# Order of work within a turn of a pipelined cross-attention stage, changed on three engines

**Trace summary.** The page is one execution under the profiler, slowest core; times in us unless marked ns, Lnnn a source line. Parts: engine busy times, 40 slices in busy tenths (PEclk is TensorE's granted clock), DMA queues, the critical chain, the costliest instruction groups (busy, mean ns, idle before and its releaser), DMA issues. The chain is left out here.

```text
span 1395.1 us, 30717 instructions
## 1 busy us (share of the span) xinstructions
PE 1159.6 (83%) x10016; PEld 826.1 (59%) x10047; DVE 869.4 (62%) x2238; ACT 834.8 (60%) x1849; POOL 578.7 (41%) x799
## 2 busy tenths in 40 slices
PE   3788799987999999999998989877778579649835
PEld 1465567665555555555555666656667466449822
DVE  3688578877566666666664777766888462127612
ACT  3666466665777777777765566536786464127513
POOL 2233354343222222222222444435655336757742
PEclk9899999999999999999999999988998759869978
DMA  9900000000000000000000000000000001124342
GB/s 309 103 19 1 8 17 11 11 11 2 1 0 0 0 0 0 0 0 0 0 0 5 2 0 0 0 9 13 12 15 11 1 0 45 54 78 106 104 155 61
DMA packets 55545, 40.65 MB, mean 29 GB/s; under 512 B 14432, under 2 KB 50016, under 8 KB 55344
## 3 DMA queue, kind: packets, MB, share of 16 engines
q1 hardware_dynamic: 50096, 27.42, 9.7%
q0 software_dynamic: 4512, 9.32, 2.1%
q10 hardware_dynamic: 864, 3.02, 0.6%
HBM read 23.21 MB, written 16.53 MB: 28 GB/s over the span
## 5 line engine op out<-in xcount | busy, mean ns | idle before, releaser
L1239 ACT ACTIVATE sm_hidden<-sm_p_h 128x1024 f32<-128x1024 f32 x128 | 124.2, 1023 | 105.4 <-PE sm_p_h L1332 103.7
L1342 PE MATMUL sm_p_g<-sm_hidden,sm_combine_t 128*64 128x512 f32 x512 | 124.1, 605 | 0.7 <-ACT sm_hidden L1239 0.7
L950 DVE TENSOR_REDUCE at_neg_max<-at_p_s 128x16 f32<-128x1024 f32 x64 | 78.4, 1224 | 41.8 <-PE at_p_s L794 41.6
L2503 POOL DMA_INDIRECT results<-ex_y_out,ex_x_in x77 | 75.6, 982 | 32.4 <-issue 18.2
L723 POOL TENSOR_TENSOR at_centred<-at_tail_total,at_tail_moments 128x256 f32<-128x256 f32 x32 | 19.6, 613 | 164.7 <-DVE at_tail_moments L110 164.7
L956 DVE TENSOR_TENSOR at_shifted<-at_p_s,at_neg_max 128x1024 f32<-128x1024 f32 x64 | 78.4, 1225 | 6.7
L910 ACT ACTIVATE at_probs_t<-at_p_pt 128x512 f32<-128x512 f32 x128 | 69.4, 594 | 22.0 <-PE at_p_pt L805 21.2
L1145 POOL TENSOR_TENSOR sm_rnorm<-sm_floor_ssq,minus_half 128x1 f32<-128x1 f32 x32 | 17.6, 549 | 156.4 <-DVE sm_floor_ssq L1419 156.4
L706 POOL TENSOR_TENSOR at_spread_k<-at_k_t,pack 128x1024 f32<-128x1024 f32 x32 | 60.6, 1893 | 47.3 <-ACT at_k_t L885 47.3
L794 PE MATMUL at_p_s<-at_spread_k,at_spread_q 64*128 64x256 f32 x512 | 76.1, 418 | 0.0
L2495 POOL DMA_INDIRECT sorted_rows<-ex_rows,ex_place x64 | 62.5, 976 | 25.5 <-issue 19.2
(11 more groups left out here) (338 smaller groups left out, 3403.3 us busy)
## 6 DMA issues: line engine op xcount, KB each, us to landing
ex_x_in<-sorted_rows SPq DMA_DIRECT2D x77, 65.0 KB, 1.8
sorted_rows<-zeros SPq DMA_DIRECT2D x1, 4966.5 KB, 40.9
ew<-w SPq DMA_DIRECT2D x1, 2048.0 KB, 13.9
at_c_in<-ctx SPq DMA_DIRECT2D x16, 128.0 KB
cr_c_in<-ctx SPq DMA_DIRECT2D x16, 128.0 KB, 2.1
ex_rows<-results SPq DMA_DIRECT2D x4, 512.0 KB, 8.2
ex_rows<-results ACTq DMA_DIRECT2D x4, 512.0 KB, 8.6
out<-X SPq DMA_DIRECT2D x8, 256.0 KB, 2.3
```

Of the source, the lines that this page charges most:

```text
L950: nc.vector.tensor_reduce(neg_max[:, p, :], p_s[p][:, :, :, :, :].rearrange("p h b j k -> p (h b j) k"), AX_X, ALU.max, negate=True).then_ ...
L1239: nc.scalar.activation(hidden[:, c, :, :].rearrange("p b h -> p (b h)"), p_h[c % 2][:, :, :].rearrange("p b h -> p (b h)"), ACT.Gelu).then ...
L1342: last = pe.matmul(p_g[rows(b), :], combine_t[:, par, c, rows(b)], hidden[:, c, b, :], start=(c == 0), stop=(c == C - 1))
L2503: nc.gpsimd.indirect_dma_start(out=results, out_offset=bass.IndirectOffsetOnAxis(ap=x_in[:, s, D + 1:D + 2].bitcast(I32), axis=0), in_=y_o ...
```

**Starting point.**

- time, median of 3: 1390.54 us (1390.48 to 1392.22)
- profiled execution, its own time: 1396.88 us
- its span in the trace: 1395.1 us
- granted TensorE clock, mean of the span: 0.928
- PE busy: 1159.6 us, 83%
- DVE busy: 869.4 us, 62%
- ACT busy: 834.8 us, 60%
- POOL busy: 578.7 us, 41%
- cross stage: first and last copy of turned probabilities (16 of them): 960.2 and 1103.7 us

**Computes.**

```python
xn = layernorm(x, ln_x_g, ln_x_b)
ln = layernorm(latents, ln_l_g, ln_l_b)
q = ln @ W_q
kv = jnp.concatenate([xn @ W_kv, ln @ W_kv], axis=1)
k, v = (kv[..., :INNER], kv[..., INNER:])
q, k, v = (to_heads(q), to_heads(k), to_heads(v))      # 2 heads of 64
qn = rmsnorm(q, q_gamma) * SCALE
kn = rmsnorm(k, k_gamma)
sim = jnp.einsum('bhid,bhjd->bhij', qn, kn)
sim = jnp.where(full_mask[:, None, None, :], sim, neg)
attn = jax.nn.softmax(sim.astype(jnp.float32), axis=-1).astype(sim.dtype)
out = jnp.einsum('bhij,bhjd->bhid', attn, v)
return out.transpose(0, 2, 1, 3).reshape(b, nl, INNER) @ W_out + b_out
```

**Modification.** Three engines each swap two neighbouring steps of a turn of the cross stage. No instruction is added or removed.

```diff
@@ tensor
         def turn(t, par, one, two, three, four):
+            if one:
+                qk_transposes(t + 1, t + 2 if two else t + 1)
             if two:
                 project_heads(t + 2, par)
-            if one:
-                qk_transposes(t + 1, t + 2 if two else t + 1)
             weigh(t)
@@ scalar
         def turn(t, par, one, two, three, four):
+            if one:
+                spread(t + 1)
             if two:
                 square(t + 2)
-            if one:
-                spread(t + 1)
             if one:
                 place_values(t + 1, 1 - par)
@@ vector
         def turn(t, par, one, two, three, four, behind=True):
+            copy_probs(t)
             if two:
                 head_norms(t + 2)
-            copy_probs(t)
             if behind:
```

**After the run.** Change in run time: -0.55%.

The changed kernel takes 1383.95 us (median of 9 runs, 1380.70 to 1387.71) beside 1390.54 us for the kernel before on the same chip. The kernel before has nine runs as well here, 1387.17 to 1396.75 us. The ratio, formed over all runs, is 0.9945, with a 95% interval of 0.9927 to 0.9963: 0.55% faster. The two medians lie 6.6 us apart.

What follows compares the result with a forecast made beforehand. It took no engine as full in the cross stage, a turn being a ring of waits with DVE nearest to full at full clock. 8 x 0.25 - 7 x 0.6 = -2.2 us gave about 1388 us, range 1382 to 1395.

Steps and rivals of the forecast that it cites:

- Which waits go: Cross stage: ACT's squares stop waiting for head projections (0.68 us a turn), PE's scores for the keys (1.3 us each).
- ACT loses 0.6 us of idle time a turn: Cross stage, ACT: it can begin right behind its exponentials, losing about 0.6 us of idle time a turn.
- What is added on DVE: Cross stage, DVE: the sum of squares (1.07 us) behind the copy makes a 9.14 us ring, about 9.25 with release.
- A full-clock turn loses 0.25 us: Cross stage: DVE's new ring, about 9.25 us against some 9.0 before, costs each full-clock turn 0.25 us.
- A reduced-clock turn gains 0.6 us: Cross stage: turns at the reduced clock, with PE's scores and mixing in a row behind ACT, gain 0.6 us each.
- Eight turns at the full clock and seven below: Cross stage: about eight turns lose 0.25 us each and seven gain 0.6 us each, -2.2 us together.
- the large term: Cross stage: the 7 x 0.6 us gain of the reduced-clock turns in the sum of -2.2 us.
- The danger it named, DVE's ring in all turns: Cross stage: DVE's ring binds all sixteen turns and its sum awaits later squares, 0.3 us a turn; kernel 1395 us.

**Why the prediction was right, and which of its terms was off.**

**The main cause, in one sentence.** The kernel became 0.55% faster because the granted clock no longer falls to its lower level, for most of 3.8 us at a time, behind PE's wait for ACT's keys in front of the scores, a wait that the swaps took away, and not because a turn is shorter at the full clock. With the old order on all engines, and PE merely kept at work during that wait, the kernel took 1382.18 us, 0.9941 of before, against 0.9945 (1383.95 us) for the change; the mean clock of the stage's middle rose from 0.91 to 1.00 in both.

**Which waits go: right.** The prediction took away ACT's wait for the head projections and PE's wait for the keys. Both are gone from the trace (8.2 us over 12 turns and 16.7 us over 13 turns before), and the scores now begin 0.8 us behind the start of the turned probabilities, where they began 1.9 to 2.2 us behind it.

**ACT loses 0.6 us of idle time a turn: wrong at the full clock.** The idle time moved instead. ACT now waits 1.4 us a turn for the turned inputs, which PE makes late because DVE's normalised inputs are late. In 110 us of the stage at the full clock ACT is idle for 20.9 us with the changed order, and for 19.2 us with the old order and PE kept at work.

**What is added on DVE: right.** It said that the sum of squares, moved behind the copy, closes a ring of copy, sum, normalisations, reciprocal, POOL's product and turned probabilities, of 9.14 us without and about 9.25 with a release. The turns measured 9.15 us on average, and one followed step by step 9.29.

**A full-clock turn loses 0.25 us: nearly right.** It went from 8.95 us to 9.15, so it lost 0.20. With PE kept at work, so that the clock stayed full, the turn was 8.94 us in the old order and 9.04 with DVE's swap alone: that swap is 0.10 of the loss.

**A reduced-clock turn gains 0.6 us: the term that was too small.** The prediction saw that such a turn puts scores and mixing in a row behind ACT, and it priced the order with seven turns left at the reduced clock. But that clock was not a condition given from outside: it went with the order, and it was back at 1.00 once PE was kept at work in that wait. Such turns went from 10.20 us to 9.15, a gain of 1.05. The prediction didn't ask what PE did just before each dip; the timeline before the change showed 0.63 us of work, 1.48 us idle, then the dip. It could not have been sure from that, as some turns had the same wait and no dip.

**Eight turns at the full clock and seven below: slightly off.** In the trace before, all fifteen turns hold nine dips, and the middle twelve are five turns without and seven with one. So the sum is 5 x 0.20 - 7 x 1.05 = -6.35 us; the twelve turns' own difference is 12 x (9.68 - 9.11) = 6.8 us. The medians differ by 6.6 us, but that this agrees is in part chance: the traced execution of before was 6.3 us slower than its median, and the two traced spans differ by 10.2 us. The prediction had -2.2 us and 1388 us. Its direction was the right one, for a gain whose main cause, the clock, is not in its sum: the large term stood for ACT's idle time and was little more than half the size measured. That the range held the result is in part luck, as it was wide enough (1382 to 1395 us) to hold no change at all.

**The danger it named, DVE's ring in all turns:** it does bind in the turn that was followed, and all middle turns have its length, but the whole order costs 0.20 us a full-clock turn and not 0.3, and it was outweighed. With the DVE swap left out of the change, so that DVE waited 1.8 us a turn for squares that ACT now makes later, the kernel took 1395.26 us, 1.0014 of before (0.9994 to 1.0034). The swap on DVE alone took 1389.81 us, 0.9978 (0.9957 to 0.9998), a part of the gain at most. So neither half gives the gain by itself: the swaps on PE and ACT alone moved PE's wait from the scores to the mixing, 1.6 us a turn, and the clock dipped behind that.

**What stays open** is why a wait of PE brings a dip in one place and not in another (below). What the changed order would be worth at a reduced clock was not measured either, since no middle turn of it ran at one. And one execution of each kernel was traced, so how the number of dips varies from run to run is not known; the mean clock of the whole span alone went from 0.923 to 0.938 between the runs of the kernel before.

**What to carry to other kernels.**

When turns of one loop come in two lengths, look at the granted clock in fine stretches and at what PE did just before each dip, before pricing any reordering: what the wait costs is not its own length alone but also the slower matmuls behind it, here 10.20 us for a turn with a dip against 8.95 for one with a wait and no dip. To learn whether the clock or the order is at work, fill the wait with harmless matmuls into a tile that is about to be overwritten, with the order left alone; here that one edit gave the whole gain (0.9941 of before, against 0.9945 for the three swaps). Look, too, at where the traced execution lies among the timed ones before counting dips in it. And price a swap for the engine nearest to full, too: moving the sum behind the copy cost 0.10 us a turn, which showed only once the clock no longer hid it.

**What the runs showed of the hardware that was not expected.**

- Behind a wait of only 1.48 us in front of the scores, with 0.63 us of matmuls and a wait of 0.23 us ahead of it, the granted clock went from 2.4 to 1.2 GHz for most of 3.8 us; PE worked without a break through that stretch (3.80 of 3.80 us). With matmuls put into this wait, no middle turn had a dip. The Trainium skill, page "TensorE: Matmul & The Clock Gate", section "What's actually happening", says that "the default state is throttled, and activity releases the throttle"; this case's rows agree, with two levels and a return behind unbroken work.
- The same wait did not always bring a dip, and its length does not decide it: in the middle twelve turns of the kernel before it was 1.26 to 1.48 us in the seven turns with a dip and 1.25 to 1.52 us in the five without. The first line below has no dip behind it, the second has one (eight matmuls take 1.16 us in the one and 1.66 in the other):

```profile
991.29 1.16 PE L1741 MATMUL cr_p_s<-cr_keys,cr_spread_q 128*128 128x128 f32 x8 [1.52 <-ACT cr_keys L1820]
...
1056.78 1.66 PE L1741 MATMUL cr_p_s<-cr_keys,cr_spread_q 128*128 128x128 f32 x8 [1.26 <-ACT cr_keys L1820]
```

- A longer wait elsewhere brought none. The changed kernel waits 1.44 to 1.69 us each turn, between the mixing and the transposes, and its clock stays at 1.00:

```profile
1031.66 1.06 PE L1758 MATMUL cr_p_o<-cr_probs_t,cr_values 128*128 128x128 f32 x8
...
1034.41 0.66 PE L1706 MATMUL cr_p_t<-pack,cr_normed 128*128 128x128 f32 x4 [1.69 <-DVE cr_normed L1901]
```

- The mean busy share of PE doesn't tell the kernels apart: 83.33 us of 110 at a clock of 1.00 in the changed kernel, 88.52 at 0.91 in the one before, and 88.58 at 1.00 in the changed kernel with four more transposes a turn. A slower clock makes matmuls longer (the mixing 1.92 us instead of 1.06), so a busier PE may be the sign of a dip and not its opposite.
